# List walk of a graph kernel: the source-side comparison for four steps in one VectorE instruction

## The chip, the cores and the metric

The kernel runs on one core of a Trainium2 chip. The metric is the device time of one execution in microseconds (us). TensorE is called PE here, its weight loads PEld, VectorE DVE, ScalarE ACT, GpSimd POOL and SyncE SP, as the profile calls them.

## The reference, cut to what matters

Four graph networks run one after the other over a graph of 3125 nodes and 53125 edges, each with a residual and a layer norm. The first computes a message for every edge and takes the mean of the messages at each edge's node; the others sum neighbours' features over the same edges.

```python
x = _layernorm(x + L0(x, edge_attr_128, src, dst, ...))   # messages of edges, mean by src
x = _layernorm(x + L1(x, edge_index, ...))                # two GCN sums over the edges
x = _layernorm(x + L2(x, edge_index, ...))                # three SAGE sums over the edges
x = _layernorm(x + L3(x, edge_index, ...))                # one mean over the edges
# L0, per edge:
h = concatenate([n_embed[senders], n_embed[receivers]])
h = tanh(h @ W0 + b0); h = tanh(h @ W1 + b1); h = h @ W2 + b2
h = h * (e_embed @ Wg)
return _segment_mean(h, senders, n_embed.shape[0])
```

## The kernel before

The kernel has three stages. The edge loop computes a message of 256 numbers for each edge and writes it, with the edge's keys, as a row of 260 numbers into a list in HBM that is sorted by bucket. The list walk, the stage of the change, goes through that list once. The aggregation then uses dense 3125x3125 edge counts in matmuls, five times in all.

The nodes are split into 25 groups (a node's number modulo 25) of 125 nodes, and these into 5 blocks of 5 groups. A bucket holds the edges whose source is in one group and whose destination is in one block: 125 buckets. The list walk has 544 steps of 128 rows each; a bucket takes as many steps as its edges need, and the edges of these inputs need 494, so that the last 50 are padding behind the last bucket, without a change of bucket. In a step:

- SP loads 128 rows of the list into one of 16 slots of `rows` (a view of R_buf; L1047), up to 16 steps ahead. Column D+1 (256 and one) is the row's source key, D+2 its place in the destination block.
- DVE makes two one-hot matrices in one of 8 slots (`HOTS`). `at_dst` (L1101) compares 0 to 639 with the row's place, 128x640. `at_src` (L1107) compares the numbers 0 to 127 plus the step's first key (`first_key`, one column a step) with the row's source key, 128x128.
- PE multiplies at_src with the two halves of at_dst (L1135, the edge counts, in F32R) and with the rows (L1139, the sums of messages, in F32), and adds into PSUM. When it is done, it raises `s_step`. It waits for `s_hot`, which DVE raises after each at_src.

Counts are collected in one of two halves of PSUM, in turns by bucket. At the end of a bucket ACT copies its half out (L1268), for two of the five blocks also the sums (L1272, L1274), fills it with zeros (L1276), and raises `s_turns`: this is called a turn here. A step may write only when the bucket two before it has had its turn; DVE waits for that on PE's behalf, ahead of at_src, with a number that it works out from a table word (`words`). Between the turns ACT, with POOL, makes the mean, residual and layer norm of the 125 nodes of a finished group (POOL's L1170, L1174, L1178, L1182, L1185).

All orders are written by hand, each engine's queue is in program order, and DVE's and PE's loops are unrolled over 32 steps (`LOADS`), 17 turns of the loop, with a load of table words at the head of each.

Of the kernel before, what the change touches and what calls it, by code (L numbers as in the profile page):

```python
# [10 lines left out]
ALU = mybir.AluOpType  # L24
# [39 lines left out]
def wait(eng, sem, value):  # L64

    if not (isinstance(value, int) and value <= 0):
        eng.wait_ge(sem, value)
# [32 lines left out]
def build(nc, xT, x, src_col, dst_col, edge_T, W0, b0, W1, b1, W2b, Wg, gW, gb1, gb2, Wl, bl, Wr, W3, b3, out):  # L100
    ctx = ExitStack()
    with ctx:
# [848 lines left out]
        def flat(X, t):  # L951

            return X[:, bass.ds(t, 1), :].rearrange("p a c -> p (a c)")
# [53 lines left out]
        with ExitStack() as pc:  # L1007
            def psb(name, shape, dt=F32):
                return sb(name, shape, dt, pc)

            def psem(name):
                return sem(name, pc)

            HOTS, LOADS = 8, 32
            rows = R_buf[:, 0:RS * RW].rearrange("p (u c) -> p u c", u=RS)
# [8 lines left out]
            number, mean_n, var, std = (psb(n, [P, 2, 1]) for n in ("number", "mean_n", "var", "std"))  # L1024
            floor, inverse, error, shift = (psb(n, [P, 2, 1]) for n in ("floor", "inverse", "error", "shift"))
            minus_one, two = psb("minus_one", [P, 1]), psb("two", [P, 1])
            most = psb("most", [P, 4])
# [4 lines left out]
            s_total, s_number, s_y, s_mean = (psem(n) for n in ("s_total", "s_number", "s_y", "s_mean"))  # L1032
            s_var, s_std, s_hn, s_xs = (psem(n) for n in ("s_var", "s_std", "s_hn", "s_xs"))
            s_high, s_low, s_unit = (psem(n) for n in ("s_high", "s_low", "s_unit"))
# [41 lines left out]
            def _(v):  # L1076
# [17 lines left out]
                def body(it, first):  # L1094
                    _, words = nc.values_load_multi_w_load_instructions(
                        turn_words[0:1, bass.ds(it * (LOADS // 4), LOADS // 4)], engines=[v.engine], min_val=0,
                        max_val=64 * BK, skip_runtime_bounds_check_because="turns before a step and up to three more")
                    for u in range(LOADS):
                        v.wait_ge(s_row[u % RS], 16 * (it * (LOADS // RS) + (u // RS + 1)))
                        wait(v, s_step, it * LOADS + (u - HOTS + 1) if not (first and u < HOTS) else 0)  # L1100
                        v.tensor_scalar(at_dst[:, u % HOTS].bitcast(F32R), iota[:], rows[:, u % RS, D + 2:D + 3], None,  # L1101
                                        ALU.is_equal)
                        before = words[u // 4] >> 6
                        if u % 4:
                            before = before + ((words[u // 4] >> (6 - 2 * (u % 4))) & 3)
# [93 lines left out]
            def _(act):  # L1199
# [48 lines left out]
                def scaled(a, z):  # L1248

                    d = dinv[:, bass.ds(a, 1)]  # L1250
                    act.wait_ge(s_hn, a + 1)
                    wait(act, s_low, a - 1)
                    act.activation(xs[:, z], flat(own, a), ACT.Copy, scale=d).then_inc(s_xs, 1)
                    act.activation(flat(high0, a).bitcast(F32R), flat(own, a), ACT.Copy, scale=d).then_inc(s_high, 1)
# [563 lines left out]
```

## Time and profile before

| | us |
|---|---|
| median of 3 timed runs | 3271.17 (3269.09 to 3275.09) |
| profiled execution, first to last instruction | 3707.1 |
| of it the list walk, 2173 to 2636 | 463 |
| PE busy in the walk | 427.55 |
| DVE busy in the walk | 423.83 |
| ACT busy in the walk | 306.11 |
| POOL busy in the walk | 94.54 |

The profiled execution is 436 us longer than the median of the timed runs; the profile doesn't tell which stages are longer under the profiler. A busy time is the union of an engine's instructions; of DVE's, one instruction's row overlaps the next one's a little, since the next starts while the one before still writes.

### The profile page before, as it was taken

Reading aid. Unit: us, or ns where it says so; the run is one execution under the profiler, and the core shown is the slowest. Engines: PE = TensorE matmul, PEld = TensorE weight load, DVE = VectorE, ACT = ScalarE, POOL = GpSimd, SP = SyncE. Lnnn points to the kernel's source line nnn. Section 1 sums busy time; section 2 is a strip of 40 time slices with the busy share of each in tenths; the row PEclk is TensorE's granted clock in tenths of the full one; section 3 lists DMA queues with packets and bytes.
Section 4 is the critical chain, followed back from the end, with each engine's and each line's share of the span. In section 5 each row is a group of like instructions: output and inputs, shape, how many; then the busy total and the mean of one; then the engine's idle time right before and its main releaser. Section 6 shows DMA issues by size and latency. Waiting matters only on the chain. (4 is left out here: it accounts for less than half of the span.)

```text
span 3707.1 us, 68629 instructions
## 1 busy us (share of the span) xinstructions
PE 3298.7 (89%) x19277; PEld 2783.2 (75%) x19278; DVE 2156.1 (58%) x5404; ACT 1576.1 (43%) x3210; POOL 1363.5 (37%) x1410
## 2 busy tenths in 40 slices
PE   7688888888888888888888889899999999999999
PEld 6466766777767666767676766777888999999888
DVE  7566666666666665666666668899444211124422
ACT  2344545554555444555454547777111111111244
POOL 2556666666666555666665422222000000000000
PEclk9799999999999999999999989999999999999999
DMA  4444444444444433444444368888755666666465
GB/s 159 138 124 129 129 129 130 136 132 126 134 133 134 124 119 118 129 132 132 135 125 120 97 190 254 253 263 264 228 176 176 205 210 211 205 218 203 144 206 163
DMA packets 288343, 605.46 MB, mean 163 GB/s; under 512 B 38577, under 2 KB 195850, under 8 KB 288266
## 3 DMA queue, kind: packets, MB, share of 16 engines
q1 hardware_dynamic: 170848, 321.14, 28.0%
q0 software_dynamic: 73216, 232.67, 20.7%
q10 hardware_dynamic: 44202, 50.63, 4.0%
q8 instruction: 47, 0.77, 0.1%
q14 instruction: 30, 0.25, 0.0%
HBM read 493.97 MB, written 110.32 MB: 163 GB/s over the span
## 5 line engine op out<-in xcount | busy, mean ns | idle before, releaser
L998 PE MATMUL bank<-ring,parts 128*128 128x320 f32 x4000 | 641.6, 316 | 5.4 <-issue 2.5
L998 PEld LDWEIGHTS bank<-ring,parts 128*128 128x128 f32 x4000 | 595.1, 188 | 16.3 <-issue 10.9
L679 PE MATMUL bank<-w2h,hidden2h 108*128 108x256 f32 x1248 | 421.0, 337 | 143.1 <-DVE rows_out L906 112.0
L624 POOL DMA_INDIRECT msgs<-rows_out,sidx x416 | 427.5, 1028 | 306.9 <-PE bank L712 157.4
L617 POOL DMA_INDIRECT p_in<-p_tab,gidx x416 | 402.1, 967 | 289.2 <-issue 125.6
L617 POOL DMA_INDIRECT q_in<-q_tab,gidx x416 | 408.7, 982 | 231.3 <-issue 116.1
L679 PE MATMUL bank<-hidden1h,w1h 128*108 128x512 f32 x936 | 422.1, 451 | 23.7 <-DVE hidden2l L867 22.0
L679 PEld LDWEIGHTS bank<-w2h,hidden2h 108*128 108x128 f32 x1248 | 248.6, 199 | 194.0 <-DVE rows_out L906 142.4
L680 PE MATMUL bank<-hidden1l,w1h 128*108 128x512 f32 x936 | 382.6, 409 | 0.1
L681 PE MATMUL bank<-hidden1h,w1l 128*108 128x512 f32 x936 | 380.0, 406 | 0.0
L681 PE MATMUL bank<-w2h,hidden2l 108*128 108x256 f32 x1248 | 366.1, 293 | 4.2 <-issue 4.1
L673 PE MATMUL bank<-ident,R_buf 128*128 128x128 f32 x1664 | 254.3, 288 | 128.5 <-DVE hidden1h L855 97.2
L786 ACT ACTIVATE hidden2h<-bank,b1c 108x512 fp32r<-108x512 f32 (+1 forms) x312 | 215.2, 690 | 359.2 <-remote 177.3
L680 PE MATMUL bank<-w2l,hidden2h 108*128 108x256 f32 x1248 | 365.4, 293 | 2.9 <-issue 2.9
L1135 PE MATMUL bank<-at_dst,at_src 128*128 128x320 f32 x1088 | 324.8, 380 | 36.9 <-DVE at_src L1107 29.8
L867 DVE TENSOR_TENSOR hidden2l<-bank,hidden2h 108x512 fp32r<-108x512 f32 (+1 forms) x312 | 215.6, 691 | 234.8 <-ACT bank L789 216.6
L673 PEld LDWEIGHTS bank<-ident,R_buf 128*128 128x128 f32 x1664 | 209.3, 149 | 177.5 <-issue 134.5
L772 ACT ACTIVATE hidden1h<-bank 128x512 fp32r<-128x512 f32 x416 | 247.4, 595 | 216.3 <-remote 139.4
L798 ACT COPY R_buf<-bank 128x256 f32<-128x256 f32 x416 | 148.2, 376 | 439.6 <-PE bank L712 292.7
L1139 PE MATMUL bank<-R_buf,at_src 128*128 128x257 f32 x1088 | 325.1, 380 | 0.0
L906 DVE TENSOR_TENSOR rows_out<-bank,R_buf 128x256 f32<-128x256 f32 x416 | 166.6, 421 | 258.6 <-ACT R_buf L798 179.4
L1101 DVE TENSOR_SCALAR at_dst<-T_buf,R_buf 128x640 fp32r<-128x640 f32 x544 | 303.9, 559 | 11.5 <-PE bank L1139 9.3
(243 smaller groups left out, 6137.6 us busy)
## 6 DMA issues: line engine op xcount, KB each, us to landing
ring<-counts SPq DMA_DIRECT2D x250, 800.0 KB, 4.3
R_buf<-msgs SPq DMA_DIRECT2D x544, 130.0 KB, 3.0
counts<-cells ACTq DMA_DIRECT2D x125, 320.0 KB, 3.4
eT<-in_edge_T SPq DMA_DIRECT2D x104, 256.0 KB
p_in<-p_tab,gidx POOLq DMA_INDIRECT x416
q_in<-q_tab,gidx POOLq DMA_INDIRECT x416
msgs<-rows_out,sidx POOLq DMA_INDIRECT x416
p_tab<-p_out SPq DMA_DIRECT2D x25, 208.0 KB, 1.9
```

The source lines that it names most:

```text
L617: pool.indirect_dma_start(out=rows_in[:, z, c], out_offset=None, in_=tab[:], in_offset=bass.IndirectOffsetOnAxis(ap=gidx[:, z, which, c:c ...
L624: pool.indirect_dma_start(out=msgs[:], in_=rows_out[:, z, c], in_offset=None, out_offset=bass.IndirectOffsetOnAxis(ap=sidx[:, z, c:c + 1], ...
L673: mm = pe.transpose(bT[c % 2][:, k * C:(k + 1) * C], pre1[:, z, c, k * P:(k + 1) * P], ident[:])
L679: pe.matmul(out, lh.bitcast(F32R), rh.bitcast(F32R), start=first, stop=False)
L680: pe.matmul(out, lh.bitcast(F32R), rl.bitcast(F32R), start=False, stop=False)
L681: return pe.matmul(out, ll.bitcast(F32R), rh.bitcast(F32R), start=False, stop=last)
L772: act.activation(hidden1h[:, z, :, e].bitcast(F32R), src, ACT.Tanh).then_inc(s_hi1, 1)
L867: v.tensor_tensor(hidden2l[0:rows_m, z, m].bitcast(F32R), bH[m % 2][0:rows_m, :], hidden2h[0:rows_m, z, m], ALU.subtract).then_inc(s_lo2, 1)
L998: mm = pe.matmul(banks[q][:, 0:NW], part[:, TB * i + a, h * P:(h + 1) * P].bitcast(dt), ring[:, slot, a].bitcast(dt), start=first and x == ...
L1101: v.tensor_scalar(at_dst[:, u % HOTS].bitcast(F32R), iota[:], rows[:, u % RS, D + 2:D + 3], None, ALU.is_equal)
L1135: pe.matmul(bank[:, half * 512:half * 512 + 2 * CW][:, bass.ds(at[u], NW)], at_src[:, u % HOTS].bitcast(F32R), at_dst[:, u % HOTS, half * ...
L1139: pe.matmul(bS[:, bass.ds(at[u], SW)], at_src[:, u % HOTS], rows[:, u % RS, 0:SW], start=False, stop=False, skip_group_check=True).then_in ...
```

## The change

The walk of DVE goes in fours (`FOUR`). For four steps at once it waits for their four slots of rows and for their four slots of one-hots, subtracts the steps' first keys from the rows' source keys (`delta`, 128x4, one of two slots), waits for that result with a semaphore of its own (`s_delta`), and compares the numbers 0 to 127 with the four differences in one instruction that writes four slots of at_src (128x512). Then come the four at_dst, one a step, each behind the wait for its turn; `s_hot` is now raised by at_dst. The sum with the first key inside the comparison is gone. A semaphore of ACT (`s_xs`), for which nobody waits, is dropped. In the changed kernel the difference is L1094, the comparison L1099 and at_dst L1107.

```diff
-                    for u in range(LOADS):
-                        v.wait_ge(s_row[u % RS], 16 * (it * (LOADS // RS) + (u // RS + 1)))
-                        wait(v, s_step, it * LOADS + (u - HOTS + 1) if not (first and u < HOTS) else 0)
-                        v.tensor_scalar(at_dst[:, u % HOTS].bitcast(F32R), iota[:], rows[:, u % RS, D + 2:D + 3], None,
-                                        ALU.is_equal)
...
-                        v.wait_ge(s_turns, before + 1)
-                        v.tensor_scalar(at_src[:, u % HOTS].bitcast(F32R), iota[:, 0:P],
-                                        first_key[:, bass.ds(it * LOADS + u, 1)], rows[:, u % RS, D + 1:D + 2],
-                                        ALU.add, ALU.is_equal).then_inc(s_hot, 1)
+                    for q in range(LOADS // FOUR):
+                        first_u = q * FOUR
+                        slots, hots = first_u % RS, first_u % HOTS
+                        for u in range(first_u, first_u + FOUR):
+                            v.wait_ge(s_row[u % RS], 16 * (it * (LOADS // RS) + (u // RS + 1)))
+                        wait(v, s_step, it * LOADS + (first_u + FOUR - HOTS) if not (first and first_u < HOTS) else 0)
+                        v.tensor_tensor(delta[:, q % 2], rows[:, slots:slots + FOUR, D + 1:D + 2].rearrange("p u o -> p (u o)"),
+                                        first_key[:, bass.ds(it * LOADS + first_u, FOUR)], ALU.subtract
+                                        ).then_inc(s_delta, 1)
+                        v.wait_ge(s_delta, it * (LOADS // FOUR) + (q + 1))
+                        shape = [P, FOUR, P]
+                        v.tensor_tensor(at_src[:, hots:hots + FOUR].bitcast(F32R),
+                                        iota[:, 0:P].unsqueeze(1).broadcast_to(shape),
+                                        delta[:, q % 2].unsqueeze(2).broadcast_to(shape), ALU.is_equal)
+                        for u in range(first_u, first_u + FOUR):
...
+                            v.wait_ge(s_turns, before + 1)
+                            v.tensor_scalar(at_dst[:, u % HOTS].bitcast(F32R), iota[:],
+                                            rows[:, u % RS, D + 2:D + 3], None, ALU.is_equal).then_inc(s_hot, 1)
```

DVE's queue before, from the second step of the walk on (ISA and REGISTER_ALU are register work of the sequencer):

```order
L1101 TENSOR_SCALAR at_dst<-T_buf,R_buf 128x640 [waits s_row2]
L1106 REGISTER_ALU x2
L1106 ISA
L1107 TENSOR_SCALAR at_src<-T_buf,R_buf 128x128 [waits s_turns]
L1101 TENSOR_SCALAR at_dst<-T_buf,R_buf 128x640 [waits s_row3]
L1106 REGISTER_ALU
L1106 ISA
L1107 TENSOR_SCALAR at_src<-T_buf,R_buf 128x128 [waits s_turns]
```

Each step has its own pair, at_dst ahead of the wait for the turn and at_src behind it. DVE's queue after the change, from the walk's first step on:

```order
L1094 TENSOR_TENSOR delta<-R_buf,T_buf 128x4 [waits s_row2,s_row3,s_row1,s_row0]
L1099 TENSOR_TENSOR at_src<-T_buf,delta 128x512 [waits s_delta]
L1106 ISA
L1107 TENSOR_SCALAR at_dst<-T_buf,R_buf 128x640 [waits s_turns]
L1106 REGISTER_ALU x2
L1106 ISA
L1107 TENSOR_SCALAR at_dst<-T_buf,R_buf 128x640 [waits s_turns]
L1106 REGISTER_ALU x2
L1106 ISA
L1107 TENSOR_SCALAR at_dst<-T_buf,R_buf 128x640 [waits s_turns]
```

at_src stands once for four steps, ahead of all waits for turns, behind the wait for four rows and for the difference; at_dst stands behind the wait for its turn, and the next four's difference and at_src stand behind the fourth at_dst. PE's queue in the walk stays as it was.

## Rows read from the trace of the kernel before

**Rows 1.** Busy us (instructions) of each engine by stretch, granted clock, DMA share, GB/s.

```profile
2173.00:2636.00 463.00, 427.55 (x2175) 343.01 (x2176) 423.83 (x1088) 306.11 (x706) 94.54 (x120) 0.99 0.86 260
2173.00:2180.00 7.00, 5.92 (x19) 5.30 (x20) 6.97 (x19) 0.00 (x0) 0.00 (x0) 0.56 0.85 232
```

**Rows 2.** Waits, 2173 to 2636: who waited for whom, us, times, longest us.

```profile
PE bank L1135 <- DVE at_src L1107: 29.8, 38, 2.5
...
DVE at_src L1107 <- ACT bank L1276: 26.0, 39, 1.8
```

**Rows 3.** Timeline of DVE, undisturbed: start us, us, instruction.

```profile
2618.70 0.54 DVE L1101 TENSOR_SCALAR at_dst<-T_buf,R_buf 128x640 fp32r<-128x640 f32 x1
2619.16 0.34 DVE L1107 TENSOR_SCALAR at_src<-T_buf,R_buf 128x128 fp32r<-128x128 f32 x1
2619.42 0.55 DVE L1101 TENSOR_SCALAR at_dst<-T_buf,R_buf 128x640 fp32r<-128x640 f32 x1
```

**Rows 4.** Timeline of PE with steps in stock: two steps' starts, three steps apart.

```profile
2182.94 0.65 PE L1135 MATMUL bank<-at_dst,at_src 128*128 128x320 f32 x2
...
2185.12 0.65 PE L1135 MATMUL bank<-at_dst,at_src 128*128 128x320 f32 x2
```

**Rows 5.** Groups of DVE, 2173 to 2636: count, busy us, mean ns, idle before and releaser.

```profile
L1101 DVE TENSOR_SCALAR at_dst<-T_buf,R_buf 128x640 fp32r<-128x640 f32 x544 | 303.9, 559 | 11.5 <-PE bank L1139 9.3 <-issue 2.1
L1107 DVE TENSOR_SCALAR at_src<-T_buf,R_buf 128x128 fp32r<-128x128 f32 x544 | 203.6, 374 | 26.3 <-ACT bank L1276 26.0
```

**Rows 6.** Timeline, DVE's at_src beside POOL's addition of two tensors.

```profile
2193.02 0.91 POOL L1170 TENSOR_TENSOR total<-spare 128x257 f32<-128x257 f32 x1 [24.53 <-ACT spare L1272]
...
2193.34 0.67 DVE L1107 TENSOR_SCALAR at_src<-T_buf,R_buf 128x128 fp32r<-128x128 f32 x1
```

**Rows 7.** Timeline of PE where its loop turns: the last step's start, the next one's.

```profile
2611.24 0.65 PE L1135 MATMUL bank<-at_dst,at_src 128*128 128x320 f32 x2
...
2612.89 0.41 PE L1135 MATMUL bank<-at_dst,at_src 128*128 128x320 f32 x1 [0.57 <-DVE at_src L1107]
```

**Rows 8.** Groups of DVE by shape, whole span: tensor_tensor of 512, 128 and 1.

```profile
L867 DVE TENSOR_TENSOR hidden2l<-bank,hidden2h 108x512 fp32r<-108x512 f32 x208 | 143.9, 692 | 119.8 <-ACT bank L789 109.7 <-issue 5.0
...
L837 DVE TENSOR_TENSOR R_buf<-p_in,q_in 128x128 f32<-128x128 f32 x416 | 119.0, 286 | 0.0
...
L379 DVE TENSOR_TENSOR sign<-turned 128x1 f32<-128x1 f32 x1 | 0.2, 160 | 0.0
```

**Rows 9.** Timeline of DVE: two that follow freely; two, the second awaiting the first.

```profile
2100.28 0.55 DVE L834 TENSOR_TENSOR R_buf<-p_in,q_in 128x384 f32<-128x384 f32 x1
2100.75 0.32 DVE L837 TENSOR_TENSOR R_buf<-p_in,q_in 128x128 f32<-128x128 f32 x1
...
2171.93 0.14 DVE L1091 TENSOR_SCALAR most<-most 1x1 f32<-1x1 f32 x1
2172.11 0.14 DVE L1092 CAST many<-most 1x1 int32<-1x1 f32 x1
```

**Rows 10.** Groups of POOL with two tensors, 2173 to 2636.

```profile
L1185 POOL TENSOR_TENSOR parts<-xs,parts 128x256 f32 (+1 forms) x24 | 23.9, 994 | 143.8 <-ACT parts L1254 143.8
L1178 POOL TENSOR_TENSOR y<-xin,total 128x256 f32<-128x256 f32 x24 | 22.0, 917 | 88.1 <-ACT xin L1214 88.1
L1170 POOL TENSOR_TENSOR total<-spare 128x257 f32<-128x257 f32 x24 | 17.3, 722 | 30.3 <-ACT spare L1272 29.8 <-issue 0.2
```

**Rows 11.** Timeline of a stall at a turn: ACT, then DVE, then PE.

```profile
2190.45 0.69 ACT L1276 COPY bank<-none 128x640 f32<-128x640 f32 x1
...
2191.18 0.35 DVE L1107 TENSOR_SCALAR at_src<-T_buf,R_buf 128x128 fp32r<-128x128 f32 x1 [1.24 <-ACT bank L1276]
...
2191.86 0.41 PE L1135 MATMUL bank<-at_dst,at_src 128*128 128x320 f32 x1 [0.58 <-DVE at_src L1107]
```

**Rows 12.** SP's first four loads of rows (timeline); all loads, median us to landing.

```profile
2169.53 1.89 SPq L1047 DMA_DIRECT2D R_buf<-msgs  x4
...
R_buf<-msgs SPq DMA_DIRECT2D x544, 130.0 KB, 3.0
```

More of the change, by code:

```diff
@@ L1012, in psem @@
                 return sem(name, pc)
-            HOTS, LOADS = 8, 32
+            HOTS, LOADS, FOUR = 8, 32, 4
             rows = R_buf[:, 0:RS * RW].rearrange("p (u c) -> p u c", u=RS)
@@ L1025, in build @@
             floor, inverse, error, shift = (psb(n, [P, 2, 1]) for n in ("floor", "inverse", "error", "shift"))
+            delta = psb("delta", [P, 2, FOUR])
+            s_delta = psem("s_delta")
             minus_one, two = psb("minus_one", [P, 1]), psb("two", [P, 1])
@@ L1032, in build @@
             s_total, s_number, s_y, s_mean = (psem(n) for n in ("s_total", "s_number", "s_y", "s_mean"))
-            s_var, s_std, s_hn, s_xs = (psem(n) for n in ("s_var", "s_std", "s_hn", "s_xs"))
+            s_var, s_std, s_hn = (psem(n) for n in ("s_var", "s_std", "s_hn"))
             s_high, s_low, s_unit = (psem(n) for n in ("s_high", "s_low", "s_unit"))
@@ L1097, in body @@
                         max_val=64 * BK, skip_runtime_bounds_check_because="turns before a step and up to three more")
-                    for u in range(LOADS):
-                        v.wait_ge(s_row[u % RS], 16 * (it * (LOADS // RS) + (u // RS + 1)))
-                        wait(v, s_step, it * LOADS + (u - HOTS + 1) if not (first and u < HOTS) else 0)
-                        v.tensor_scalar(at_dst[:, u % HOTS].bitcast(F32R), iota[:], rows[:, u % RS, D + 2:D + 3], None,
-                                        ALU.is_equal)
-                        before = words[u // 4] >> 6
-                        if u % 4:
-                            before = before + ((words[u // 4] >> (6 - 2 * (u % 4))) & 3)
-                        v.wait_ge(s_turns, before + 1)
-                        v.tensor_scalar(at_src[:, u % HOTS].bitcast(F32R), iota[:, 0:P],
-                                        first_key[:, bass.ds(it * LOADS + u, 1)], rows[:, u % RS, D + 1:D + 2],
-                                        ALU.add, ALU.is_equal).then_inc(s_hot, 1)
+                    for q in range(LOADS // FOUR):
[13 more added lines that the diff above has]
+                        for u in range(first_u, first_u + FOUR):
+                            before = words[u // 4] >> 6
+                            if u % 4:
+                                before = before + ((words[u // 4] >> (6 - 2 * (u % 4))) & 3)
+                            v.wait_ge(s_turns, before + 1)
+                            v.tensor_scalar(at_dst[:, u % HOTS].bitcast(F32R), iota[:],
+                                            rows[:, u % RS, D + 2:D + 3], None, ALU.is_equal).then_inc(s_hot, 1)
@@ L1252, in scaled @@
                     wait(act, s_low, a - 1)
-                    act.activation(xs[:, z], flat(own, a), ACT.Copy, scale=d).then_inc(s_xs, 1)
+                    act.activation(xs[:, z], flat(own, a), ACT.Copy, scale=d)
                     act.activation(flat(high0, a).bitcast(F32R), flat(own, a), ACT.Copy, scale=d).then_inc(s_high, 1)
```

## The prediction

> **What bounds the kernel now.** The change touches one stage, the list walk, from 2173 to 2636 us: 463 of the 3707.1 us of the profiled execution. I read first the busy times of that stretch [rows 1]: PE 427.55 and DVE 423.83 of 463, so two engines are nearly full, and ACT at 306.11 is not idle either. Then who waited for whom in it [rows 2], then the timeline at two undisturbed places. There DVE starts an at_dst every 0.72 us, 0.46 for the at_dst itself and 0.26 for the at_src behind it [rows 3]; and PE, where it has steps in stock, starts one every (2185.12 - 2182.94) / 3 = 0.727 us [rows 4]. That is the fact on which all rests: **the two engines have the same pace**. DVE is not ahead of PE, and after any stop of DVE it gains 0.007 us a step, so PE stops as well and nothing is made up.
>
> The 463 us then come apart like this. 544 steps by 0.727 are 395.5 us, a floor that PE sets and that the change does not touch. What lies above it:
> - Turns: DVE waits 26.0 us, 39 times, for ACT to empty a PSUM half, and PE waits 29.8 us, 38 times, for at_src behind it [rows 2].
> - POOL in DVE's way: an undisturbed at_dst takes 0.54 to 0.55 us, so 0.545, and an at_src 0.34 [rows 3], the means are 559 and 374 ns [rows 5]: 544 x (0.014 + 0.034) = 26.1 us. The place: DVE's at_src, 0.34 long elsewhere, takes 0.67 while POOL adds two tensors [rows 6].
> - PE's own loop turn, every 32 steps: from 2611.24 to 2612.89, 1.65 us where a step takes 0.727 [rows 7], so 0.92 us, 16 times: 14.7 us. (The row names at_src as what ended it; DVE was at work all the while.)
>
> The sum is 395.5 + 26.0 + 26.1 + 14.7 = 462.3, against 463. So it is understood where the stage's time goes.
>
> **The change part by part.** Four at_src instructions become two: a key difference (tensor_tensor, 128x4) and one comparison of 128x512 that reads two SBUF tensors. Neither stands in this walk, so their prices come from the nearest rows. The comparison: a tensor_tensor of 128x512 takes 692 ns elsewhere, one of 128x128 takes 286 [rows 8]. From start to start it is less: 0.47 where the instruction lasts 0.55 [rows 9], so I take 0.692 - 0.08 = 0.61 us. The difference: a tensor_tensor of 128x1 takes 160 ns [rows 8], and an instruction that waits for its forerunner's result starts 0.18 behind the start of one that lasts 0.14 [rows 9]; so 0.16 + 0.04 = 0.20 us. Four steps then cost DVE 0.20 + 0.61 + 4 x 0.46 = 2.65 us in place of 4 x 0.72 = 2.88, while PE needs 4 x 0.727 = 2.91. So **the change frees 0.23 us of DVE in four steps, 136 times, 31 us in all, and none of it shortens a stretch without stops**: PE's 0.727 holds there. What it buys is a lead of 2.91 - 2.65 = 0.26 us each four steps, with which DVE can hide its own stops.
>
> *POOL's stops, part hidden.* There are 72 such POOL instructions (three groups of 24 [rows 10]), 0.36 us of loss each (26.1 / 72). Between two stalls at a turn lie 494 / 38 = 13 steps (the last 50 of the 544 are padding without a turn), some three fours, so the lead grows from nothing to about 0.8 us (3 x 0.26) and is nothing again. It covers most of one stop of 0.36 and little of the second. Besides, PE that comes earlier to a turn that ACT has not made yet only waits there. I take half: -13 us; the ends are 0 and -26.
>
> *The wait for the turn* moves from the at_src (0.34 us) to the at_dst (0.545) that must be done before PE starts. In the stall shown, ACT's emptying starts at 2190.45 and lasts 0.69, at_src starts at 2191.18 and PE at 2191.86 [rows 11]. Each of the 38 stalls gets 0.545 - 0.34 = 0.205 longer: +7.8 us. Queued behind that wait on DVE are now the other at_dst of the four and the next four's difference and comparison.
>
> *The four as a unit.* A turn can fall on each of its four steps. After a stall on its last step, the next at_dst comes 0.46 + 0.20 + 0.61 = 1.27 us later, and PE, which needs 0.727, stands for 0.54; on the third 0.46 and 0.727 more are on either side, 0.28; on the second 0.01; on the first 0. The mean is 0.21, by 38 stalls: +7.9 us. If ACT's turn leaves PE a step in stock, it is less; the low end is 0.
>
> *The start.* The first difference waits for four rows of messages in place of one. Their loads are issued from 2169.53 to 2171.42 and take 3.0 us to land [rows 12], so it starts at about 2174.4 and not at 2173.03, and the first step is ready after 0.20 + 0.61 + 0.545 = 1.36 us where it took 0.81. That is 1.9 us, partly behind PE's slow start (0.56 of the full clock from 2173 to 2180 [rows 1]): +1.5.
>
> The order of register work on DVE's queue stays short, and the semaphore taken from ACT (s_xs) had no waiter: both nothing. Covers: the loads of later rows run up to 16 steps ahead, 11.6 us, against 3.0 to land; taking them in fours costs four steps of that, 2.9 us.
>
> Sum: -13 + 7.8 + 7.9 + 1.5 = **+4.2 us**, taken as +4. PE goes from the walk straight into the next stage, so it reaches the end whole. Against the profiled execution that is 3707.1 to 3711 us. The median of the timed runs, 3271.17, is 436 us shorter than the profiled execution; no row tells from which stages, so I carry the difference over as it stands: 3275.
>
> The rows show what POOL costs DVE at present: its three groups of two-tensor work take 17.3 + 22.0 + 23.9 = 63.2 us [rows 10], and DVE loses 26.1 by them, in the place shown 0.33 us by an add of 0.91 [rows 6]. Beside this stands a rule of the Trainium skill (SBUF — State Buffer, § Who interferes with whom): a DVE instruction with two SBUF inputs contends with a GpSimd instruction that reads SBUF, and the one that comes second "fully blocks" for the whole of the other. By the rule the new comparison would be stopped for POOL's whole instruction, and the sum would be that of rival (d); the row of the present at_src shows a third of it.
>
> **The rivals.** (a) *The lead hides all.* If the lead is there whenever POOL stops DVE, all 26 us go; for it speaks that 31 us of DVE time are freed. Then PE has steps in stock at most turns too, and the term of the four is halved: -26 + 7.8 + 4 + 1.5 = -13, so 3258. Against it: 39 stalls at turns that ACT makes [rows 2], each of which empties the lead.
>
> (b) *The comparison and its difference are too long.* At the upper ends, 0.69 with no overlap and 0.33 for the difference (an instruction of 0.29 like that of 128x128, and 0.04), four steps cost DVE 1.02 + 4 x 0.46 = 2.86: almost no lead, at most 2 us hidden. The stop after a stalled turn becomes 0.46 + 1.02 - 0.727 = 0.75 on the last step, 0.49 on the third, 0.22 on the second: a mean of 0.365, 13.9 us. Sum: -2 + 7.8 + 13.9 + 1.8 = +22, so 3293. It decides where difference and comparison together pass 2.91 - 1.84 = 1.07 us: from there PE waits for DVE in every four. For it: strided rows of R_buf and two broadcast operands, which no row of the walk shows; against it: 692 ns for 512 elements elsewhere.
>
> (c) *Nothing is freed at all*, since ACT's turns set the pace: then POOL's stops are only exchanged for waits at turns, and the later at_dst costs +7.8 + 1.5 = 9, so 3280. For it: ACT is busy for 306 us and is waited for 39 times; against it: ACT itself stood waiting for PE most of its free time.
>
> (d) *POOL stops the comparison for its whole instruction.* The 72 stops then cost DVE 63.2 us and not 26.1, and with half of it hidden as before the sum is (63.2 - 26.1) / 2 = 18.5 higher, +23, so 3294. For it: the comparison reads two SBUF tensors, as POOL does, which the present at_src doesn't. Against it: the rows of the at_src beside POOL [rows 6].
>
> **How the numbers follow.** The forecast, near no change with the walk's end moved by -5 to +9 us, has 0.52; (a) 0.18; (b) 0.14; (c) 0.11; (d) 0.05. The predicted time is the forecast's, 3275. The range reaches from (a), 3257, to just short of (b) and (d), 3291. A measurement of this kernel can tell about 0.2%, 6.5 us, from no change. Faster by more: (a) nearly whole and little of the forecast, 0.18. Slower by more: (b), (d), most of (c), and the forecast's upper part, 0.34. Within: 0.48.
>
> **What would show it.** In the profile of the changed kernel: a comparison of 0.69 us, a difference of 0.16 to 0.2, at_dst starting every 0.46; PE's step at 0.727 in the padding at the end, as before; PE's waits for DVE in the walk not below 29.8 us, now named after at_dst, and its longest after a turn on the third or fourth step of a four; at_dst and comparison still stretched beside POOL, but with PE at work. The prediction is wrong if PE's step in the padding changes, if PE's waits for DVE fall under 20 us (then (a)), or if the comparison with its difference takes over 1.07 us from the difference's start to the first at_dst (then (b)).

## The result, and the profile after

The changed kernel takes **3283.5 us** (median of 6 runs, 3278.7 to 3288.3) against 3270.4 (3269.0 to 3275.1) for the kernel before on the same chip: a ratio of **1.0036, interval 1.0026 to 1.0047**, so slower by 12 to 13 us. The time lies in the range of the prediction, 8 us above the forecast of 3275; its likeliest case, within 0.2%, did not come, but the slower side, which had 0.34.

The profiled execution spans 3286.6 us, close to its median. The one of before was 436 us longer than its median, and all of that lies ahead of the walk: there the walk begins at 2174 us, here at 1738. Behind the walk the two differ by 1.2 us (1071.1 and 1072.3). So it is enough to lay the two walks side by side, from PE's first matmul of the walk to its first of the next stage: 462.0 us before, 476.2 after, **+14.2 us**.

The walk of after, the views of [rows 1] and [rows 2]: the stretch, then the waits in it (us in total, times, longest).

```profile
1737.00:2214.30 477.30, 428.26 (x2176) 359.06 (x2177) 389.49 (x815) 306.82 (x706) 89.13 (x120) 0.98 0.83 252
```

```profile
DVE at_dst L1107 <- ACT bank L1275: 56.1, 69, 2.0
PE bank L1134 <- DVE at_dst L1107: 48.5, 63, 3.3
...
DVE delta L1094 <- PE bank L1138: 24.0, 24, 2.3
```

DVE is busy for 389.5 us in place of 423.8, 34 us less, so the change does to DVE what it says. But **PE waits for DVE 48.5 us, 63 times, where it waited 29.8, 38 times**. And DVE stands 56.1 us at ACT's turns (26.0 before), and 24.0 us (9.3 before) where it waits for PE to free the slots of a whole four. The time that DVE gained is nearly all in these two waits (44.8 us more than before), ahead of work that PE then wants.

The prices are as forecast. Groups of DVE in the walk (count, busy us, mean ns, idle before), then the difference and the comparison with least, median and longest ns, then an undisturbed four in the padding at the end.

```profile
L1107 DVE TENSOR_SCALAR at_dst<-T_buf,R_buf 128x640 fp32r<-128x640 f32 x544 | 282.2, 573 | 56.3 <-ACT bank L1275 56.1
L1099 DVE TENSOR_TENSOR at_src<-T_buf,delta 128x512 fp32r<-128x512 f32 x136 | 99.0, 728 | 4.7
L1094 DVE TENSOR_TENSOR delta<-R_buf,T_buf 128x4 f32<-128x4 f32 x135 | 27.0, 200 | 24.3 <-PE bank L1138 24.0
```

```profile
L1099 DVE TENSOR_TENSOR at_src<-T_buf,delta x136: 691/692/1256, 1736.7 to 2209.2; 128x512 fp32r<-128x512 f32 x136
...
L1094 DVE TENSOR_TENSOR delta<-R_buf,T_buf x136: 144/156/723, 1736.5 to 2209.0; 128x4 f32<-128x4 f32 x136
```

```profile
2200.28 0.16 DVE L1094 TENSOR_TENSOR delta<-R_buf,T_buf 128x4 f32<-128x4 f32 x1 [0.17 <-PE bank L1138]
2200.48 0.69 DVE L1099 TENSOR_TENSOR at_src<-T_buf,delta 128x512 fp32r<-128x512 f32 x1
2201.09 1.93 DVE L1107 TENSOR_SCALAR at_dst<-T_buf,R_buf 128x640 fp32r<-128x640 f32 x4
```

From start to start 0.20, 0.61 and (1.93 - 0.55) / 3 = 0.46: the three numbers of the prediction. POOL takes as much from DVE as before: by the means over the medians 544 x 0.026 + 136 x 0.036 + 136 x 0.044 = 25 us, against 26.1.

**Where PE loses it** is read from the starts of its 544 steps. What a gap between two steps has above 0.7265 us (a step with steps in stock) is put down to the step that came late: the first one of a loop turn of 32, the first of a bucket (a turn), the first of a four, or another. The last two are then parted, over all positions, by whether an instruction of DVE that lasted over 0.1 us longer than its median, as POOL stretches it, ended within 1.8 us ahead of the late step (a stretched difference reaches PE some 1.5 us after its end). Gaps below 0.7265 stand as "short". Worked out from the timeline, in us, for all kernels of this study that keep the walk's order (those from the second on have a mask in two waits, below):

```
kernel              walk  loop   first of  first of  other  short |  the two columns before "short":
                          turns  bucket    a four    steps  gaps  |  beside a stretch / without
before             462.0  20.2    27.6       5.2     18.3   -4.5  |     19.6 / 3.9
after              476.2  25.0    31.1      27.3      5.0   -7.4  |     19.2 / 13.1
before_m           464.4  21.2    29.0       4.6     18.4   -4.0  |     19.4 / 3.6
after_m            473.9  24.8    30.8      25.7      5.0   -7.6  |     19.4 / 11.3
src_first          468.8  21.4    30.3       5.5     20.5   -4.0  |     22.3 / 3.7
after_narrow       462.5  21.6    36.7       9.2      6.0   -6.3  |      9.8 / 5.4
before_short_turns 429.7  20.9     4.6       2.0     10.4   -3.3  |     10.2 / 2.2
after_short_turns  423.4  18.5     2.7       9.2      2.3   -4.5  |      7.7 / 3.7
before_early       461.1  28.7    24.1       3.3     14.4   -5.4  |     13.4 / 4.3
after_early        468.8  33.3    24.2      11.0     12.0   -7.4  |     13.9 / 9.1
```

Before to after: loop turns +4.8, turns +3.5, first steps of a four +22.1, other steps -13.3, short gaps -2.9; sum +14.2. The losses beside a stretch stay as they were (19.6 and 19.2); within a four they are nearly gone (15.1 to 1.8), and they come back at the head of the next. These columns part POOL and the head of a four only roughly, since a head with a stretch ahead of it stands whole in the first. In the changed kernel 23 such heads lose 17.3 us, 0.75 each, and 46 heads without one lose 10.0, 0.22 each; if the 23 hold the same 0.22, about 14 of the 19.2 us are POOL's.

Two heads of a four in the trace show how. First a stall on the last step of a four (step 219), with no instruction of DVE stretched (timeline of DVE and PE):

```profile
1933.97 0.55 DVE L1107 TENSOR_SCALAR at_dst<-T_buf,R_buf 128x640 fp32r<-128x640 f32 x1 [1.25 <-ACT bank L1275]
1934.44 0.15 DVE L1094 TENSOR_TENSOR delta<-R_buf,T_buf 128x4 f32<-128x4 f32 x1
1934.62 0.69 DVE L1099 TENSOR_TENSOR at_src<-T_buf,delta 128x512 fp32r<-128x512 f32 x1
...
1934.86 0.56 PE L1134 MATMUL bank<-at_dst,at_src 128*128 128x320 f32 x2 [0.28 <-DVE at_dst L1107]
1935.23 1.01 DVE L1107 TENSOR_SCALAR at_dst<-T_buf,R_buf 128x640 fp32r<-128x640 f32 x2
...
1936.12 0.57 PE L1134 MATMUL bank<-at_dst,at_src 128*128 128x320 f32 x2 [0.27 <-DVE at_dst L1107]
```

Behind that step's at_dst stand the next four's difference and comparison. PE gets its next step 1936.12 - 1934.86 = 1.26 us later, 0.53 more than a step, the 0.54 of the prediction. Then the same with POOL beside it:

```profile
1948.91 0.55 DVE L1107 TENSOR_SCALAR at_dst<-T_buf,R_buf 128x640 fp32r<-128x640 f32 x1 [1.08 <-ACT bank L1275]
...
1949.80 0.56 PE L1134 MATMUL bank<-at_dst,at_src 128*128 128x320 f32 x2
1950.00 0.84 POOL L1184 TENSOR_TENSOR parts<-xs,parts 128x256 f32 x1 [8.14 <-ACT parts L1253]
1950.17 2.79 DVE L1107 TENSOR_SCALAR at_dst<-T_buf,R_buf 128x640 fp32r<-128x640 f32 x4
1950.90 0.79 POOL L1169 TENSOR_TENSOR total<-spare 128x257 f32<-128x257 f32 x1
...
1951.53 0.56 PE L1134 MATMUL bank<-at_dst,at_src 128*128 128x320 f32 x2 [0.74 <-DVE at_dst L1107]
```

Here PE stands for 1951.53 - 1949.80 - 0.73 = 1.00 us: 0.53 for the head of the four and, whole on top of it, 0.47 of POOL's stop. The first two at_dst of that four, shown one by one:

```profile
1950.17 1.02 DVE L1107 TENSOR_SCALAR at_dst<-T_buf,R_buf 128x640 fp32r<-128x640 f32 x1
...
1951.12 0.93 DVE L1107 TENSOR_SCALAR at_dst<-T_buf,R_buf 128x640 fp32r<-128x640 f32 x1
```

The first lasts 1.02 us in place of 0.55, beside L1184, and PE waits for it. The second is stretched by 0.38 beside L1169; of that, PE's next step, at 1952.38, is late by 0.12. There was no lead, since DVE stood at the turn for 1.08 us just before.

### The profile page after: what moved, and what is told of

Same layout as the page of the kernel before. It is cut to its first block and busy times, and to the rows that moved or that the text cites. A ratio compares the mean times of both kernels' runs of the same rounds, so it can differ in the third digit from the quotient of the medians.

```text
span 3286.6 us, 67949 instructions
## 1 busy us (share of the span) xinstructions
PE 3155.3 (96%) x19277; PEld 2724.5 (83%) x19278; DVE 2112.8 (64%) x5132; ACT 1590.4 (48%) x3210; POOL 1330.5 (40%) x1410
## 5 line engine op out<-in xcount | busy, mean ns | idle before, releaser
L612 POOL DMA_INDIRECT msgs<-rows_out,sidx x416 | 411.0, 988 | 152.1 <-issue 95.4
L667 PE MATMUL bank<-hidden1h,w1h 128*108 128x512 f32 x936 | 407.2, 435 | 1.9 <-DVE hidden2l L855 1.9
L667 PE MATMUL bank<-w2h,hidden2h 108*128 108x256 f32 x1248 | 403.9, 324 | 0.0
L1134 PE MATMUL bank<-at_dst,at_src 128*128 128x320 f32 x1088 | 340.2, 394 | 51.2 <-DVE at_dst L1107 48.5
L669 PE MATMUL bank<-w2h,hidden2l 108*128 108x256 f32 x1248 | 351.2, 281 | 0.0
L668 PE MATMUL bank<-w2l,hidden2h 108*128 108x256 f32 x1248 | 350.9, 281 | 0.0
L1107 DVE TENSOR_SCALAR at_dst<-T_buf,R_buf 128x640 fp32r<-128x640 f32 x544 | 282.2, 573 | 56.3 <-ACT bank L1275 56.1
L1134 PEld LDWEIGHTS bank<-at_dst,at_src 128*128 128x128 f32 x1088 | 199.0, 192 | 121.1 <-issue 91.5
L661 PE MATMUL bank<-ident,R_buf 128*128 128x128 f32 x1664 | 235.7, 275 | 20.0 <-DVE R_buf L825 12.5
L762 ACT ACTIVATE bank<-bank 128x512 f32<-128x512 f32 x416 | 242.1, 582 | 13.2
```

Of the source, the lines that this page charges most:

```text
L612: pool.indirect_dma_start(out=msgs[:], in_=rows_out[:, z, c], in_offset=None, out_offset=bass.IndirectOffsetOnAxis(ap=sidx[:, z, c:c + 1], ...
L661: mm = pe.transpose(bT[c % 2][:, k * C:(k + 1) * C], pre1[:, z, c, k * P:(k + 1) * P], ident[:])
L667: pe.matmul(out, lh.bitcast(F32R), rh.bitcast(F32R), start=first, stop=False)
L668: pe.matmul(out, lh.bitcast(F32R), rl.bitcast(F32R), start=False, stop=False)
L669: return pe.matmul(out, ll.bitcast(F32R), rh.bitcast(F32R), start=False, stop=last)
L762: act.activation(src, src, ACT.Tanh).then_inc(s_th1, 1)
```

## The experiments

Two theories were set against each other. **Theory 1**: the wait for a turn, in order on DVE's queue, empties DVE's lead at each stall; what comes behind it (the 0.80 us of a four's difference and comparison, and POOL's stops) therefore falls on PE. **The rival**: these losses belong to the comparison as such, one piece of 0.80 us with its slots freed by fours, and to POOL, turns or no turns.

**The base.** For the study the two waits on loaded numbers are bounded by a mask.

```
-    act.wait_ge(s_step, end[b])
+    act.wait_ge(s_step, end[b] & 1023)
...
-    before = words[u // 4] >> 6
+    if u % 4 == 0:
+        upto = (words[u // 4] >> 6) & 511
+    before = upto
...
```

> The kernel before, with the two waits on loaded numbers bounded by a mask (the end of a bucket & 1023 on ACT, the turn number & 511 once for four steps on DVE); all else is as it was. It is the base for every other run here. All theories: the mask costs nothing, since DVE's and ACT's register work runs beside their instructions: 1.000, 3270 us, the walk 462 us.

> The changed kernel with the same two masks. All theories: 1.0036 of the kernel before, as without masks, the walk about 476 us, with PE's losses in it as in the changed kernel: some 31 us at first steps of a bucket, 27 at first steps of a four, 25 at loop turns of 32 steps.

Measured: 3272.3 us, ratio 1.0001 (0.9992 to 1.0010), and 3282.7 us, 1.0035 (1.0023 to 1.0047). As expected; the walks are 464.4 and 473.9 us, and +9.5 us is the difference that all pairs below are held against. With and without the mask, the walk of the same kernel differs by 2.4 us from trace to trace (462.0 and 464.4, 476.2 and 473.9), so a few us between two single walks are not much.

**The moved wait alone.** The kernel before with the order of its two instructions turned:

```
+    v.tensor_scalar(at_src[...], ...)
     v.wait_ge(s_turns, before + 1)
-    v.tensor_scalar(at_src[...], ...).then_inc(s_hot, 1)
+    v.tensor_scalar(at_dst[...], ...).then_inc(s_hot, 1)
```

> The kernel before (with the masks), at_src of each step issued ahead of the wait for the turn and at_dst behind it; no fours, no difference. It has the moved wait alone. My working: at_dst is 0.205 us longer than at_src, 38 stalls, +7.8 us, ratio 1.0024. By the changed kernel's trace (PE starts 0.92 us behind ACT's turn and not 0.83) +0.09 at each of some 52 stalls: +4.7 us, 1.0014. If the grouping into fours alone made the loss: 1.000.

Measured: 3276.6 us, ratio 1.0010 (1.0001 to 1.0019), the walk 468.8 us, +4.4. Its waits:

```profile
PE bank L1137 <- DVE at_dst L1110: 34.2, 45, 2.5
DVE at_dst L1110 <- ACT bank L1278: 30.5, 42, 1.6
```

PE waits 34.2 us for DVE where it waited 30.8 in the masked kernel before. The later at_dst costs about 4 us and not 7.8: by the median PE starts 0.92 us behind the end of ACT's clearing where it was 0.83, 0.09 more a stall, not 0.205. An at_dst lasts 0.2 us longer than an at_src, but it starts 0.03 us behind the clearing, where at_src started 0.15 behind it: at_src needed a register instruction of its own line between the wait and its start. So the moved wait explains less than half of the loss. The 4.4 us is not much beside the 2.4 between traces, and the table has only 1.3 of it at first steps of a bucket.

**A short comparison.** The changed kernel with a comparison of 64 elements in place of 512:

```
-    shape = [P, FOUR, P]
+    shape = [P, FOUR, 16]
-    v.tensor_tensor(at_src[:, hots:hots + FOUR], iota[:, 0:P]..., delta..., ALU.is_equal)
+    v.tensor_tensor(at_src[:, hots:hots + FOUR, 0:16], iota[:, 0:16]..., delta..., ALU.is_equal)
```

> The changed kernel (with the masks) with a comparison of 16 of the 128 columns (64 elements a partition in place of 512; at_src is zero elsewhere, so most messages are left out of the sums). The comparison falls by some 0.47 us, and four steps cost DVE 2.2 us against PE's 2.91. Theory 1 (DVE's lead, 0.26 us in a four, is emptied at each turn, so that POOL's stops and the 0.80 us of difference and comparison fall on PE at the next first step of a four): with 0.73 us gained in each four and a head of 0.35 us, both are hidden; the 27 us lost at first steps of a four fall to 5 or less, the walk to 450 to 456 us, ratio 0.993 to 0.996. Rival (those 27 us are waits for ACT, for free slots or for rows of messages, which a shorter comparison doesn't shorten): they stay over 18 us, the walk over 465 us, ratio above 1.000.

Measured: 3270.5 us, ratio 0.9992 (0.9983 to 1.0001), the walk 462.5 us: no faster than the kernel before, with a comparison of 225 ns in place of 692. The comparison (least, median and longest ns), and its walk's waits:

```profile
L1100 DVE TENSOR_TENSOR at_src<-T_buf,delta x136: 224/225/798, 1737.3 to 2195.8; 128x64 fp32r<-128x64 f32 x136
```

```profile
DVE at_dst L1110 <- ACT bank L1278: 88.2, 81, 2.8
...
PE bank L1137 <- DVE at_dst L1110: 37.9, 51, 3.4
DVE delta L1095 <- PE bank L1141: 28.1, 28, 2.0
```

The losses at first steps of a four fall from 25.7 to 9.2 us, so they are the head's length and not slots or rows, and those beside a stretch from 19.4 to 9.8, though POOL stretches DVE hardly less (22.6 us in place of 24.7). The rival's bound (over 18) is missed, theory 1's (5 or less) too. But both expected totals were wrong in the same way: 136 x 0.47 = 64 us less DVE work gave 11 us, and 5.9 us of what was won is lost again at turns (first steps of a bucket 30.8 to 36.7). DVE stands at ACT's turns for 88.2 us. Most of what DVE is spared here turns into waiting at turns.

**Turns made short.** In both kernels ACT copies and clears one column of each block at a turn, in place of 640 and 257:

```
-    act.copy(cells[:, w], src)
+    act.copy(cells[:, w, :, 0:1], src[:, :, 0:1])
-    act.copy(src, none[:, 0:2 * NW]...)
+    act.copy(src[:, :, 0:1], none[:, 0:2]...)
```

The two copies of the sums (bS) are cut to one column likewise.

> The kernel before (with the masks), but ACT copies and clears only one column of each block at a turn (most counts and sums are left out, so the output is another one). Turns are then made within about 1 us of the end of a bucket and not in 2. All theories: the losses at first steps of a bucket fall from 29 to 10 us or less; POOL's stops stay on the path, since DVE at 0.72 us a step gains nothing on PE: some 23 us elsewhere as before, and 21 at the loop turns. Walk 464 to 438 to 446 us, ratio 0.992 to 0.995.

> The changed kernel (with the masks), with the same edit at the turns, and the same parts left out. Theory 1 (the wait at the turn empties the lead, so that POOL's stops and the head of a four fall on PE): without stalls the lead of 0.26 us a four adds up, the 26 us at first steps of a four fall to 10 or less, those at first steps of a bucket from 31 to 8 or less; walk 474 to 425 to 437 us, ratio 0.987 to 0.991, and faster than the kernel before with the same edit by 5 to 18 us. Rival (the head of a four, 0.80 us in one piece with the slots freed by fours, uses up the lead by itself, turns or no turns): the 26 us stay over 18, and the changed kernel stays slower than the kernel before with the same edit by 5 to 12 us.

Measured: 3240.6 us (3236.1 to 3242.9), 0.9896 (0.9880 to 0.9913), and 3234.4 us (3231.3 to 3237.6), 0.9880 (0.9864 to 0.9897); the walks are 429.7 and 423.4 us. The first fell 8 us below the 438 to 446 expected, the second 2 below its 425. **The sign turns**: with the turns out of the way the changed kernel is 6.2 us faster by the medians of four runs each (the two intervals overlap) and 6.3 us shorter in the walk, where it is 10 us slower with the turns as they are. The 6 us by itself is not far above the noise; the swing of 16 is. The waits in the walk, of the kernel before and of the changed one:

```profile
PE bank L1139 <- DVE at_src L1111: 19.1, 17, 2.5
...
DVE at_src L1111 <- ACT bank L1280: 3.6, 7, 0.8
```

```profile
DVE delta L1096 <- PE bank L1142: 21.2, 32, 2.3
PE bank L1138 <- DVE at_dst L1111: 18.0, 18, 3.3
DVE at_dst L1111 <- ACT bank L1279: 6.5, 13, 1.1
```

And DVE's instructions there, whose stretch by POOL is no smaller:

```profile
L1103 DVE TENSOR_SCALAR at_dst<-T_buf,R_buf 128x640 fp32r<-128x640 f32 x544 | 297.5, 547 | 5.1 <-PE bank L1143 3.6 <-issue 1.5
L1111 DVE TENSOR_SCALAR at_src<-T_buf,R_buf 128x128 fp32r<-128x128 f32 x544 | 208.4, 383 | 3.7 <-ACT bank L1280 3.6
```

```profile
L1111 DVE TENSOR_SCALAR at_dst<-T_buf,R_buf 128x640 fp32r<-128x640 f32 x544 | 283.6, 580 | 7.1 <-ACT bank L1279 6.5
L1101 DVE TENSOR_TENSOR at_src<-T_buf,delta 128x512 fp32r<-128x512 f32 x135 | 95.5, 707 | 4.6
```

DVE's instructions are stretched by 27.6 and 27.8 us in all (counting those stretched by over 0.1 us), as with the turns in place (26.2 and 24.7). What PE loses beside them falls from 19.4 to 7.7 us in the changed kernel, and its first steps of a four from 25.7 to 9.2. That is theory 1. The lead itself can be worked out too: PE's start of a step, less the end of DVE's last one-hot for it and the 0.335 us that PE starts behind that end after a stall. At the first step of a four the changed kernel has a median of 0.0 us at most positions in the loop with the turns as they are, and about 0.2 with short ones. One part I had not expected: in the kernel before, too, the loss beside stretches halves, 19.4 to 10.2, though its DVE has no slack of its own. DVE does get ahead there, at each loop turn of PE, where PE loses 1.3 us (20.9 by 16) while DVE works on: its median lead there is 1.0 us and lasts some 17 steps. With the turns in place it is 0.4 to 0.6 us and gone at the eighth step. The rival keeps a share: 9.2 us at first steps of a four stay without stalls, and DVE stands for 21.2 us until PE has freed a four's slots. Of the thirteen heads there that lose over 0.3 us, twelve have a stretched instruction in the 3 us ahead of them, and two of these a stall of 1 us at a turn as well; the thirteenth is at the walk's fifth step.

**The wait taken off DVE, on PE.** In both kernels PE waits for the turn, and DVE does not:

```
-    v.wait_ge(s_turns, before + 1)
...
+    before = upto + ((words[u // 4] >> (6 - 2 * (u % 4))) & 3)
+    pe.wait_ge(s_turns, before + 1)
     pe.wait_ge(s_hot, i + 1)
```

> The kernel before, but PE waits for ACT's turn itself, ahead of a step's matmuls, and DVE no longer does; DVE may then build ahead of a turn that is not made. Theory 1 (DVE, in order, stands at the turn, and so can't keep a lead): the stall at a turn gets shorter by the at_src of 0.34 us and some latency, about 0.5 us at each of 38 stalls, -15 to -25 us; POOL's stops (26 us on DVE) stay on the path, since DVE at 0.72 us a step gains nothing on PE at 0.727. Walk 437 to 447 us, ratio 0.993 to 0.995. Theory 2 (what costs is the comparison and POOL's stops of DVE, wherever the wait stands): the same here. If PE's own queue is what ends up late (register work for the wait, eight more numbers to load at each loop turn), a step in the padding takes more than 0.727 us, or the loop turns cost more than 20 us.

> The changed kernel, but PE waits for ACT's turn itself, ahead of a step's matmuls, and DVE does not. Theory 1: freed of the wait, DVE keeps the 0.26 us that it gains in each four, so POOL's stops (18 us on the path in the changed kernel) and the head of each four (9 us) are hidden, and the stalls at turns lose the 0.55 us of at_dst: the walk falls by 45 to 60 us, to 416 to 431 us, ratio 0.987 to 0.991, and it is faster than the kernel before with the same edit by 10 to 25 us. Theory 2: losses at the first step of a four stay (27 us), only the turns get cheaper: about 450 us, slower than the kernel before with the same edit by some 10 us.

Measured: 3351.4 us, 1.0246 (1.0232 to 1.0260), and 3357.0 us, 1.0264 (1.0250 to 1.0278); the walks are 546.9 and 547.8 us. This is the third case of the expectation, and it tells nothing of theory 1: PE's own queue is now the bound. Three steps in the padding of the first, where no turn is left:

```profile
2266.15 0.56 PE L1137 MATMUL bank<-at_dst,at_src 128*128 128x320 f32 x2
...
2267.10 0.57 PE L1137 MATMUL bank<-at_dst,at_src 128*128 128x320 f32 x2
...
2268.06 0.55 PE L1137 MATMUL bank<-at_dst,at_src 128*128 128x320 f32 x2
```

A step takes 0.955 us, 0.23 more than the matmuls need. One wait on a register's value and the register work ahead of it are more than PE's queue can do beside its step. The two kernels come out alike, since PE's queue sets the pace in both.

**The wait taken off DVE, on SP.** SP waits for the turns and raises a semaphore for each step, so PE has one more wait, with a number that it has already. The wait stands behind the load of the row eight steps further on.

```
-    v.wait_ge(s_turns, before + 1)
...
     load(it * RS + u, u, at[u])
+    sp.wait_ge(s_turns, before + 1)
+    sp.sem_inc(s_ok)
...
     pe.wait_ge(s_hot, i + 1)
+    pe.wait_ge(s_ok, i + 1)
```

> The kernel before (with the masks), but the turns are waited for on SP's queue, which then adds one to a semaphore for each step, and PE waits for that semaphore beside at_src's, with the same number; DVE waits for no turn. PE has one wait more in a step and no further register work. Theory 1: stalls at turns get shorter by at_src and its latency, about 0.5 us at each of some 50; POOL's stops (26 us) stay on the path, since DVE at 0.72 us a step gains nothing on PE. Walk 435 to 447 us, ratio 0.991 to 0.995. If PE's queue is at its limit with one wait more: a step in the padding over 0.73 us.

> The changed kernel with the same edit: SP waits for the turns and gives the steps free, DVE waits for no turn (the semaphore that the difference raises is another one, nothing else). Theory 1: DVE keeps the 0.26 us that it gains in each four, POOL's stops and the head of a four are hidden, the stalls lose the at_dst: walk 416 to 431 us, ratio 0.987 to 0.991, and 10 to 25 us faster than the kernel before with the same edit. Theory 2 (the comparison's cost and POOL's stops stay on the path wherever the turn is waited for): the 27 us at first steps of a four stay, about 450 us, slower than the kernel before with the same edit by some 10 us.

Measured: 3390.3 us, 1.0361 (1.0347 to 1.0376), and 3395.0 us, 1.0370 (1.0355 to 1.0384); walks of 581.1 and 585.0 us. Worse still, and again no test of theory 1. Waits of the first, up to 2215 us of a walk that lasts from 1742 to 2323:

```profile
DVE at_dst L1122 <- PE bank L1157: 70.7, 74, 4.7
...
PE bank L1153 <- SPq L1074: 55.6, 22, 9.3
DVE at_dst L1122 <- DMA R_buf<-msgs: 47.1, 77, 2.3
```

In that stretch PE waits for SP's queue 55.6 us, and DVE waits 47.1 us for rows of messages, which has no row among the waits of before. So SP is late both with setting steps free and with the loads that stand behind its waits for turns. The median step takes 0.83 us; whether SP or PE's second wait sets that, these runs don't part.

**The wait on DVE, one step late.** at_dst and at_src are built without the turn; the wait and a bare addition to the semaphore come behind the next step's work.

```
-    v.wait_ge(s_turns, before + 1)
-    v.tensor_scalar(at_dst[:, u % HOTS]..., ALU.is_equal).then_inc(s_hot, 1)
+    v.tensor_scalar(at_dst[:, u % HOTS]..., ALU.is_equal).then_inc(s_none, 1)
+    if u:
+        gate(it, words, u - 1)
```

gate waits for that step's turn (s_turns) and for its at_dst (s_none), and then does v.sem_inc(s_hot). In the kernel before it stands behind at_src in the same way.

> The kernel before (with the masks), but DVE builds at_dst and at_src of a step without waiting for the turn, and announces the step to PE one step late: behind the at_src of step u it waits for the turn of step u-1 and then only adds one to the semaphore. At a stall PE then needs no at_src behind ACT's turn, and DVE has one step more in stock. Theory 1: PE starts some 0.2 us behind the turn and not 0.83, at about 52 stalls; the 29 us at first steps of a bucket fall to 10 or less; the 33 us elsewhere stay or fall a little (DVE at 0.72 us a step has no more to hide with than that one step). Walk 464 to 435 or 450 us, ratio 0.991 to 0.996. Rival (the two more waits and the added instruction take DVE over 0.727 us a step): DVE sets the pace, a step in the padding over 0.73, no gain or a loss.

> The changed kernel (with the masks), with the same edit: at_dst of a step is built without waiting for the turn, and behind it DVE waits for the turn of the step before and adds one to the semaphore. Theory 1 (the wait at the turn, in order on DVE, emptied the lead): now the difference, the comparison and the first at_dst of a four stand ahead of the wait for the last step of the four before, so a stall costs PE no at_dst and no head of a four, and the 0.26 us gained in a four is kept. Losses at first steps of a bucket from 31 to 10 us or less, at first steps of a four from 26 to 12 or less; walk 474 to 425 or 445 us, ratio 0.986 to 0.994, and faster than the kernel before with the same edit. Rival (comparison and POOL's stops cost PE as much wherever the wait stands): only the turns get cheaper, walk about 450 us, and slower than the kernel before with the same edit by some 10 us. If the added instruction costs DVE over 0.06 us a step, the lead is gone again and both lose.

Measured: 3271.4 us, 0.9998 (0.9989 to 1.0007), walk 461.1; and 3279.0 us, 1.0025 (1.0016 to 1.0035), walk 468.8. The waits of PE and of DVE for PE, of the changed kernel with this edit:

```profile
DVE delta L1106 <- PE bank L1149: 47.7, 32, 4.1
PE bank L1145 <- DVEq L1094: 43.5, 42, 3.7
```

Theory 1's mechanism shows in one place: first steps of a four fall from 25.7 to 11.0 us, since a four's head now stands ahead of the wait. But neither total was right. By the median PE starts 0.48 us behind a turn, not 0.2, so first steps of a bucket fall to 24 us and not to 10; the loop turns lose 8 us more in both kernels (21.2 to 28.7, 24.8 to 33.3), where the last step of 32 is announced ahead of DVE's own loop turn (that this is the cause was not tried); and the losses beside POOL's stretches fall only to 13 and 14 us. The changed kernel stays 7.7 us slower in the walk than its partner, as the rival said (some 10). One step built ahead is a lead of 0.7 us, and a head with a POOL stop on it takes more; that this is all that kept the pair from theory 1's numbers was not tried.

No kernel that computes the whole result beat the kernel before.

## Why the prediction's range held and its sum did not

- **What bounds the walk: right.** Equal paces of PE and DVE, 0.727 us a step in the padding before and after, turns and POOL above that. That its parts came so close to 463 was in part luck: the loop turns cost 20.2 us and not 14.7 (one place stood for sixteen), what PE loses beside stretches is 19.6 and not 26.1, and short gaps give 4.5 back.
- **The prices: right.** 0.16, 0.20, 0.61, 0.46 as forecast; DVE lost 34 us of work, 31 forecast.
- **POOL's stops half hidden, -13: this step failed.** Little or nothing was hidden: PE lost 19.6 us beside stretched instructions before and 19.2 after, or about 14 if the heads' own part is taken out. I counted 0.26 us of lead a four as if it came evenly. It comes as a saw tooth: DVE gains 0.27 us with each at_dst and gives 0.80 back in one piece at the next head, so a head needs 0.54 us in stock before there is anything for POOL. A stall on the way takes all. With the turns shortened more than half is hidden (7.7 us left), as the step had assumed. What was mis-sized is not the lead but how long it lives.
- **The later at_dst, +7.8: the sign right, the size double.** +4.4 by itself (with 2.4 us between traces of one kernel), +3.5 at first steps of a bucket in the changed kernel.
- **The four as a unit, +7.9: about right.** Losses without a stretch outside turns and loop turns rose from 3.9 to 13.1 us, +9.2, some 2 of it once near the start, and single heads show the 0.54 worked out. If the heads with a stretch hold 0.22 each too, it is some 5 us more, taken from POOL's part.
- **The loop turns, at nothing: missed.** +4.8. Each loop turn of 32 steps is the head of a four too, with its 0.80 us on DVE. Without long turns they cost no more than before (18.5 and 20.9), so this too is lead that is not there.
- **The start, +1.5: a half.** From the start of DVE's last instruction ahead of the walk to PE's first in it took 1.97 us before and 2.73 after, +0.75, which lies ahead of the walk as counted here:

```profile
1735.39 0.14 DVE L1082 CAST many<-most 1x1 int32<-1x1 f32 x1
...
1736.52 0.16 DVE L1094 TENSOR_TENSOR delta<-R_buf,T_buf 128x4 f32<-128x4 f32 x1 [0.99 <-DMA R_buf<-msgs]
...
1738.11 0.82 PE L1134 MATMUL bank<-at_dst,at_src 128*128 128x320 f32 x2 [3.25 <-DVE at_dst L1107]
```

So the sum reads, from the forecast's +4.2: POOL +12.6 (-0.4 in place of -13), loop turns +4.8, the four +1.3, the later at_dst -4.3, the start -0.75, the short gaps -2.9 (not in my sum); together +15.0, and the walk with its start got 14.2 + 0.75 = 15.0 longer. The medians differ by 13. The terms for POOL and for the four are as sure as the split between them; their sum is not touched by it. The range held by its width: its upper end came from (b) and (d), and neither came.

Of the rivals, (a) needs turns that don't stop DVE; (b) is out, since difference and comparison take 0.80 us of the 1.07; (d) is out by its price, since the comparison's mean is 728 ns and all of DVE's stretch is 25 us and not 63; (c) is nearest, +9 with POOL's stops exchanged for waits at turns, and the short comparison shows its mechanism at work. The test named for the forecast, at_dst and comparison stretched "with PE at work", is what the profile of after denies.

DVE's losses beside POOL bear on the rule that the prediction set against the rows, and the prediction read those rows wrongly. In [rows 6] at_src starts 0.32 us into POOL's 0.91, but it ends 0.08 us behind POOL's end: it was held up to that end, not for a third. So it is throughout the walk of after: each of DVE's 56 stretched instructions ends at a fixed time behind the end of the POOL instruction beside it, 0.02 us for the difference, 0.35 for at_dst and 0.55 for the comparison (all within 0.01), whenever POOL had begun. POOL is held in turn: where no instruction of DVE is at work as they start, its three groups take 0.63 to 0.64 us (L1184 0.73), and 1.25 where they start just behind the start of a comparison. The Trainium skill (SBUF — State Buffer, § Who interferes with whom) has the second instruction block for the whole of the first; the trace agrees. Rival (d) came out too dear, since POOL's spans, from which it was priced, hold POOL's own wait for DVE, and about a quarter of these POOL instructions met none of DVE's. The three groups in the trace of after (least, median and longest ns):

```profile
L1177 POOL TENSOR_TENSOR y<-xin,total x25: 637/877/1285, 1763.5 to 2217.7; 128x256 f32<-128x256 f32 x25
L1184 POOL TENSOR_TENSOR parts<-xs,parts x25: 727/849/1086, 1773.9 to 2223.8; 128x256 f32 x22, 128x256 fp32r<-128x256 f32 x3
L1169 POOL TENSOR_TENSOR total<-spare x25: 630/786/1178, 1757.8 to 2215.9; 128x257 f32<-128x257 f32 x25
```

## What to carry to other kernels

Work taken off an engine that only keeps pace with its consumer is worth the lead that survives to the next stop. Before counting on it, look at what stands in order on that engine's queue between two such stops: a wait for a third engine there sets the lead to nothing, and an instruction that serves four steps asks for a lead of its own before it pays. Test it by shortening the third engine's work in both versions: here that turned the sign. And a wait is not free where it is moved to: on PE's queue and on SP's it cost 80 to 120 us.

## What the runs showed of the hardware

- One wait on a register's value and its register work in each step took PE's step from 0.727 to 0.955 us, though its matmuls were unchanged.
- A two-tensor instruction of POOL holds DVE's next instruction up to its own end, and waits itself for the one that DVE is at. So POOL's stop of DVE hardly depends on DVE's instruction: the longest stretch is 0.57 us for a difference of 4 elements (723 against 156 ns), 0.56 for a comparison of 512 (1256 against 692) and 0.52 for an at_dst (1065 against 547).
- A semaphore raised by DVE's queue behind a wait, with nothing left to compute, still let PE start only 0.48 us (median) behind the end of ACT's clearing.
- Behind the wait for a turn on DVE's queue at_src, with one register instruction between the wait and its start, started 0.15 us after ACT's clearing ended; at_dst, with none there, 0.03.
